# Attention and experts in one kernel: query and key stacks copied within SBUF, and a reordered prologue

### What is the reference?

```python
def attention(x, Wq, Wk, Wv, Wo):            # x: 4 x 1024 x 128
    q, k, v = heads(x @ Wq), heads(x @ Wk), heads(x @ Wv)
    q, k = rope(q), rope(k)                  # t * cos + rotated(t) * sin
    s = where(causal, q @ k.T / sqrt(8), -inf)
    return merge(softmax(s) @ v) @ Wo
def ffn(h, Wr, W1, W2):                      # E = 8 experts, F = 512
    w, i = top_2(softmax(h @ Wr));  w = w / sum(w)
    return sum over the two i: w * (relu(h @ W1[i]) @ W2[i])
x = layernorm(x + attention(x));  out = layernorm(x + ffn(x))
```

### What does the change do?

- The stacks are copied from `parts` to `stq` and `stk` by DMAs within SBUF, 16 for each unit in place of 10 loads; the two DRAM tensors and their stores go. Keys and queries of a unit can be copied at separate steps. For the first two units the sync queue and ScalarE's queue take half of the copies each; the other two are copied during unit 0.
- `stq` has the layout 2 x 1024 instead of 2 x 2 x 512. A shift takes four DMAs instead of two, since the order of the rows in `mparts` follows the new layout.
- x of sequences 1 to 3, Wr and W1, and the blank rows of the experts' tables are fetched or stored during units 0 and 1 (the step IN) and no longer at the start. The cos and sin tables go over ScalarE's queue, and each weight has its own semaphore.
- TensorE multiplies the identity by itself 8 times before x is there, and 4 times before the first projection (`keep_going`). GpSimd makes the last split step of the first keys. The fills of `stk` cover all 128 rows and come early; most constants come after the values are laid out.

```diff
     p = lambda *ms: [("P", 1, 0, m) for m in ms]
     split = lambda which, i: [("G", 1, which, i)]
     return {0: p(0), 1: p(3), 2: p(4), 3: split(1, 0), 5: split(1, 1) + split(1, 2) + p(1), 6: p(2),
-            7: [("SQ", 1, 0, 1)] + split(0, 0), 9: split(0, 1) + split(0, 2), 10: p(5),
-            11: [("SQ", 1, 0, 0), ("SK", 1, 0, 0)]}
+            7: split(0, 0), 8: [("SK", 1, 0, 1), ("SK", 1, 1, 1)], 9: split(0, 1) + split(0, 2), 10: p(5),
+            12: [("SK", 1, 0, 0), ("SK", 1, 1, 0)]}
...
+def both(g):
+    return [("SK", 1, g, which) for which in (1, 0)]
...
-                0: [("SK", 1, 1, 0)], 6: laid(0), 7: laid(1), 8: laid(2), 10: [("SK", 1, 2, 0)]}), late=2))
+                6: laid(0), 7: laid(1), 8: laid(2), 10: both(2)})))
...
-    own = {6: [("SK", 1, 3, 0)], 8: laid(3)}
+    own = {6: both(3), 8: laid(3)}
...
-    steps = [("P", 1, 0, m) for m in (0, 3, 4)] + [("G", 1, 1, i) for i in range(SPLIT_STEPS)] + [("SQ", 1, 0, 1)]
-    steps += [("P", 1, 0, 1), ("P", 1, 0, 2)] + [("G", 1, 0, i) for i in range(SPLIT_STEPS)] + [("SQ", 1, 0, 0)]
-    steps += [("SK", 1, g, 0) for g in range(NG)] + [("P", 1, 0, 5)] + laid(*range(NG))
+    steps = [("P", 1, 0, m) for m in (0, 3, 4)] + [("G", 1, 1, i) for i in range(SPLIT_STEPS)]
+    steps += [("P", 1, 0, 1), ("P", 1, 0, 2)] + [("G", 1, 0, i) for i in range(SPLIT_STEPS)]
+    steps += [("P", 1, 0, 5)] + both(0) + both(1) + laid(*range(NG))
     first, second = maxima_of(1, 0), maxima_of(1, 1)
-    extra = output_steps(1, 0, True)
+    extra = merge(output_steps(1, 0, True), {2: both(2), 9: both(3), 12: [("IN", 0, 0, 0)]})
     steps += first[:M_HALF + LEAD]
     steps += frame(1, 0, first[M_HALF + LEAD:], extra, stop=E_HALF)
     steps += second[:3] + [("MT", 1, 0, 1)] + second[3:LEAD]
     steps += frame(1, 0, second[LEAD:], extra, start=E_HALF)
-    steps += frame(1, 1, maxima_of(1, 2), output_steps(1, 1, False))
+    steps += frame(1, 1, maxima_of(1, 2), merge(output_steps(1, 1, False), {6: [("IN", 0, 0, 1)], 12: [("IN", 0, 0, 2)]}))
...
-        stq = [sb(f"stq{g}", [P, 2, 2, 512]) for g in range(NG)]
+        stq = [sb(f"stq{g}", [P, 2, S]) for g in range(NG)]
...
+        def load_stack(eng, bb, g, which, halves):
+            eng.wait_ge(split_chain, SPLIT_STEPS * (2 * bb + 2 - which))
+            for j in range(2):
+                for a in halves:
+                    h = G * g + 2 * j + a
+                    for r in range(2):
+                        rows = slice(TILE_ROWS * a + 2 * DK * r, TILE_ROWS * a + 2 * DK * (r + 1))
+                        if which:
+                            eng.dma_start(stk[g][rows, j, :], parts[DK * h:DK * h + DK, 1, r:r + 1, :].to_broadcast([DK, 2, S])
+                                          ).then_inc(stack_in[g], 16)
+                        else:
+                            eng.dma_start(stq[g][rows, j, :], parts[DK * h:DK * h + DK, 0, :, :]).then_inc(stack_in[g], 16)
+        def on_two_queues(steps, db, g):
+            return steps is before and g < 2
         @block.sync
         def _(sp):
             xv = x.rearrange("b (t p) d -> p (b t) d", p=P)
             sp.dma_start(xall[:, 0:NT, :], xv[:, 0:NT, :]).then_inc(x_in, 16)
-            for dst, src in ((wq, Wq), (wk, Wk), (wv, Wv), (wo, Wo), (cosT, cos), (sinT, sin)):
+            sp.dma_start(wk[:, :], Wk).then_inc(wk_in, 16)
+            sp.dma_start(wq[:, :], Wq).then_inc(wq_in, 16)
+            for dst, src in ((wv, Wv), (wo, Wo)):
                 sp.dma_start(dst[:, :], src).then_inc(w_in, 16)
-            sp.dma_start(xall[:, NT:, :], xv[:, NT:, :]).then_inc(x_rest_in, 16)
-            sp.dma_start(wr[:, :], Wr).then_inc(wr_in, 16)
-            sp.dma_start(w1s[:, :, :], W1.rearrange("e h f -> h e f")).then_inc(we_in, 16)
-            def store_parts(bb, which):
-                sp.wait_ge(split_chain, SPLIT_STEPS * (2 * bb + 2 - which))
-                for at, part in enumerate(((0, 1), (0, 0, 1, 1))[which]):
-                    sp.dma_start((q_dram, k_dram)[which][bb, :, at], parts[:, which, part, :]).then_inc(parts_out, 16)
-            def load_stack(bb, g):
-                sp.wait_ge(parts_out, PART_STORES * (bb + 1))
-                for a in range(2):
-                    heads = q_dram[bb, G * g:G * g + G].rearrange("(j a) n d s -> a (n d) j s", a=2)[a]
-                    for r in range(2):
-                        rows = slice(TILE_ROWS * a + 2 * DK * r, TILE_ROWS * a + 2 * DK * (r + 1))
-                        for half in range(2):
-                            sp.dma_start(stq[g][rows, half, :, :], heads[:, :, 512 * half:512 * half + 512]
-                                         ).then_inc(stack_in[g], 16)
-                    sp.dma_start(stk[g][TILE_ROWS * a:TILE_ROWS * a + PRODUCT_ROWS, :, :],
-                                 k_dram[bb, G * g:G * g + G].rearrange("(j a) n d s -> a (n d) j s", a=2)[a]
-                                 ).then_inc(stack_in[g], 16)
             def shift_rows(b, n, g, half):
                 s, used = slot_of(b, n)
                 sp.wait_ge(left[s], used + 1)
-                for a in range(2):
-                    row = TILE_ROWS * a + SHIFT_AT
-                    sp.dma_start(stq[g][row:row + 2, half, :, :],
-                                 mrow[16 * a:16 * a + 16, half, :]).then_inc(mrow_in[half], 16)
-            for i in range(2):
-                for t in range(BLANKS):
-                    if i == 0 and t == 0:
-                        sp.wait_ge(consts, N_CONSTS)
-                    at = E * REGION[i] + P * t
-                    sp.dma_start(x_rows[i][at:at + P, :], blank[:, E + t, :]).then_inc(spare_in, 16)
+                for j in range(2):
+                    for a in range(2):
+                        row, at = TILE_ROWS * a + SHIFT_AT, 16 * a + 8 * j
+                        sp.dma_start(stq[g][row:row + 2, j, 512 * half:512 * half + 512],
+                                     mrow[at:at + 8, half, :]).then_inc(mrow_in[half], 16)
+            def bring(m):
+                if m == 0:
+                    sp.dma_start(xall[:, NT:, :], xv[:, NT:, :]).then_inc(x_rest_in, 16)
+                elif m == 1:
+                    sp.dma_start(wr[:, :], Wr).then_inc(wr_in, 16)
+                    sp.dma_start(w1s[:, :, :], W1.rearrange("e h f -> h e f")).then_inc(we_in, 16)
+                else:
+                    sp.wait_ge(consts, N_CONSTS)
+                    for i in range(2):
+                        for t in range(BLANKS):
+                            at = E * REGION[i] + P * t
+                            sp.dma_start(x_rows[i][at:at + P, :], blank[:, E + t, :]).then_inc(spare_in, 16)
...
-                        load_stack(b + db, g)
+                        load_stack(sp, b + db, g, m, (0,) if on_two_queues(steps, db, g) else (0, 1))
...
+            def keep_going(n):
+                for i in range(n):
+                    nc.tensor.matmul(slot[SLOTS - 1][:, 1, P * (i % 4):P * (i % 4) + P], ident[:, :], ident[:, :],
+                                     start=True, stop=True, skip_group_check=True)
+            keep_going(8)
...
+                        if steps is before:
+                            keep_going(4)
                         taken(pe, b, steps, "P", 1, 0, 0)
-                        pe.wait_ge(w_in, 96)
+                        pe.wait_ge(wk_in, 16)
+                    elif m == 4:
+                        pe.wait_ge(wrot, 2)
+                    elif m == 2:
                         pe.wait_ge(wrot, 4)
+                    elif m == 1:
+                        pe.wait_ge(wq_in, 16)
+                    else:
+                        pe.wait_ge(w_in, 32)
...
+            for dst, src in ((cosT, cos), (sinT, sin)):
+                act.dma_start(dst[:, :], src).then_inc(tables_in, 16)
...
+                    if kind == "SK" and on_two_queues(steps, db, g):
+                        act.wait_ge(zeroed[g], 2)
+                        load_stack(act, b + db, g, m, (1,))
...
             def stack_keys(g):
-                for a in range(2):
-                    ones = slice(TILE_ROWS * a + PRODUCT_ROWS, TILE_ROWS * (a + 1))
-                    nc.vector.memset(stk[g][ones, :, :], 1.0).then_inc(zeroed[g], 1)
-            stack_keys(0)
-            dve.wait_ge(w_in, 96)
-            for w, r in ((wq, wqr), (wk, wkr)):
+                nc.vector.memset(stk[g][:, :, :], 1.0).then_inc(zeroed[g], 1)
+            def turned(w, r):
                 pair = w[:, :].rearrange("p (c two) -> p c two", two=2)
                 rot = r[:, :].rearrange("p (c two) -> p c two", two=2)
                 nc.vector.tensor_scalar(rot[:, :, 0], pair[:, :, 1], -1.0, None, ALU.mult).then_inc(wrot, 1)
                 nc.vector.tensor_copy(rot[:, :, 1], pair[:, :, 0]).then_inc(wrot, 1)
+            stack_keys(0)
+            stack_keys(1)
+            dve.wait_ge(wk_in, 16)
+            turned(wk, wkr)
+            dve.wait_ge(wq_in, 16)
+            turned(wq, wqr)
```

(138 more changed lines are left out.)

### What does the profiler show before the change?

How to read it: one execution, slowest core, us unless ns; L and a number is a source line. 1 busy time by engine, 2 the same in 40 slices (tenths; PEclk the granted TensorE clock), 3 DMA queues, 4 the chain that set the end, 5 groups by cost and what they waited for, 6 DMA issues and landing times.

```text
span 841.8 us, 18851 instructions
## 1 busy us (share of the span) xinstructions
PE 720.1 (86%) x7222; PEld 444.5 (53%) x7222; DVE 548.6 (65%) x921; ACT 432.2 (51%) x538; POOL 247.0 (29%) x291
## 2 busy tenths in 40 slices
PE   5056999999998999998999899998998989999780
PEld 3033444444544444454444445454445989999780
DVE  4766876777688676878776667858771536424553
ACT  1002565465655546565553546546577556665440
POOL 8100000400041750004075000405400635776561
PEclk9556999999999999999999979969999999999885
DMA  8691000282200128120012822000402222336422
GB/s 265 216 157 20 2 4 2 74 179 53 53 1 3 45 72 190 52 53 2 4 43 68 193 53 52 2 3 20 135 3 58 75 58 72 98 88 187 115 68 89
DMA packets 50935, 61.58 MB, mean 73 GB/s; under 512 B 7616, under 2 KB 36288, under 8 KB 50848
## 3 DMA queue, kind: packets, MB, share of 16 engines
q1 hardware_dynamic: 46304, 50.99, 24.7%
q0 software_dynamic: 4544, 9.38, 3.1%
HBM read 33.77 MB, written 26.05 MB: 71 GB/s over the span
## 4 chain that ended last, share of the span: by engine, by line
PE 56%; DVE 15%; ACT 7%; DMA 6%; SPq 6%; issue 4%; POOL 3%; ACTq 1%; POOLq 0%
PE opsum L771 13%; PE slot L842 9%; DVE negm L1092 9%; PE slot L920 8%; PE slot L815 7%; ACT probs L1013 5%; PE opsum L935 4%; PE slot L935 4%; SPq L657 3%; DMA q_dram<-parts 2%; SPq L647 2%; PE slot L797 2%; PE slot L859 2%; DMA early<-k_dram 2%; POOL x_rows L1345 2%
## 5 line engine op out<-in xcount | busy, mean ns | idle before, releaser
L1013 ACT ACTIVATE probs<-slot 128x1024 f32<-128x1024 f32 (+1 forms) x320 | 298.1, 938 | 287.1 <-PE slot L853 178.8
L1092 DVE TENSOR_REDUCE negm<-slot 128x2 f32<-128x1024 f32 (+2 forms) x320 | 353.1, 1116 | 103.5 <-PE slot L826 75.1
L771 PE MATMUL opsum<-probs,vaug 128*32 128x256 f32 (+3 forms) x2304 | 183.8, 404 | 2.3 <-ACT probs L1013 2.2
L1362 POOL DMA_INDIRECT y_rows<-xT,xins x78 | 81.7, 1047 | 111.7 <-DVE xT L1152 99.9
L815 PE MATMUL slot<-early,stq 62*128 62x512 f32 (+3 forms) x384 | 79.5, 442 | 35.9 <-issue 25.6
L842 PE MATMUL slot<-stq,early 64*128 64x512 f32 (+3 forms) x384 | 79.4, 437 | 15.9 <-DMA stq<-mrow 8.1
L920 PE MATMUL slot<-xinT,parts 128*128 128x128 f32 x624 | 85.7, 282 | 0.2 <-issue 0.2
L920 PEld LDWEIGHTS slot<-xinT,parts 128*128 128x128 f32 x624 | 78.6, 197 | 1.5 <-DVE xinT L1140 1.0
L815 PE MATMUL slot<-stk,stq 62*128 62x512 f32 (+3 forms) x384 | 74.3, 414 | 5.8 <-DVE negm L1092 4.9
L842 PE MATMUL slot<-stq,stk 64*128 64x512 f32 (+3 forms) x384 | 78.0, 432 | 1.4 <-ACT probs L1013 0.5
L771 PEld LDWEIGHTS opsum<-probs,vaug 128*32 128x32 f32 x2304 | 49.9, 109 | 54.1 <-issue 39.7
(11 more groups left out here) (171 smaller groups left out, 783.7 us busy)
## 6 DMA issues: line engine op xcount, KB each, us to landing
k_dram<-parts SPq DMA_DIRECT2D x16, 512.0 KB, 5.6
stq<-q_dram SPq DMA_DIRECT2D x128, 64.0 KB, 3.6
xins<-x_rows SPq DMA_DIRECT2D x78, 65.0 KB, 1.8
q_dram<-parts SPq DMA_DIRECT2D x8, 512.0 KB, 6.1
early<-k_dram SPq DMA_DIRECT2D x16, 256.0 KB, 5.0
stk<-k_dram SPq DMA_DIRECT2D x16, 256.0 KB, 4.2
yk<-y_rows SPq DMA_DIRECT2D x6, 512.0 KB, 5.1
w1s<-in_L_ffn_W_dram SPq DMA_DIRECT2D x1, 2048.0 KB, 9.2
```

The source lines that it names most:

```text
L771: mm = nc.tensor.matmul(opsum[half][32 * h:32 * h + 32, 512 - w + first:512 - w + last], vaug[g][:, j, h, :], probs[k % RING][:, bank, col ...
L1013: nc.scalar.activation(probs[m % RING][:, :, 0:wide], slot[s][:, :, 0:wide], ACT.Exp, scale=SCALE).then_inc(left[s], 1)
L1092: nc.vector.tensor_reduce(dst, src, AX.X, ALU.max, negate=True).then_inc(left[s], 1)
L1362: nc.gpsimd.indirect_dma_start(y_rows, bass.IndirectOffsetOnAxis(ap=xin[k % XB][:, D:D + 1].bitcast(U32), axis=0), y[k % YB], None).then_i ...
```

### What were the times without the change?

| what | before |
|---|---|
| median of 3 runs | 842.08 us |
| the profiled execution: time, span in the trace | 843.59 us, 841.8 us |
| mean granted TensorE clock | 0.928 |
| busy: TensorE, VectorE, ScalarE, GpSimd | 720.1, 548.6, 432.2, 247.0 us |
| from 0 to 28 us: TensorE busy, granted clock, DMA share | 12.93 us, 0.94, 0.74 |
| from 28 to 47 us: the same | 0.01 us, 0.50, 0.85 |
| from 47 to 90 us: the same | 30.94 us, 0.62, 0.47 |
| from 90 to 250 us: the same | 149.17 us, 0.99, 0.21 |
| DMAs into `stq`, issue to landing: shortest, median, longest | 2.1, 3.6, 10.5 us |

### What was expected?

The prediction took the start as bound by one chain without overlap, and TensorE as over 90% busy afterwards. Gains of 20 us (first score matmul) and 5 us (shift) made 842 - 25 = 817 us, 8 times in 10 between 808 and 829.

### What happened to the run time?

Change in run time: +0.9%.

The kernel did not become faster: 849.04 us (median of 4, 846.39 to 851.09) against 841.44 us (median of 4) for the kernel before, measured beside it, a ratio of 1.009 with a 95% interval of 1.0046 to 1.0134. That is slightly slower, by about 1%; in 13 other runs the kernel before took 839.08 to 851.41 us, so that the missing gain is far clearer than the small loss. The prediction said 817 us, between 808 and 829.

A forecast was written before the change was run, and what follows sets the result against it.

The forecast's parts named there:

- The start: Up to the first exponential's scores, where nothing overlaps: 20 us from an earlier first score matmul, 5 from the shift wait.
- the first score matmul: At the start: at about 27 us instead of 47.0, 20 us earlier, after four loads per queue issued in 1.74 us.
- The stores through DRAM: At the start, between the split and the loads from DRAM: these stores, 11.6 us, vanish.
- The split queries: At the start: ready near 21.7 us instead of 26.6, with 5 us taken for earlier weights, GpSimd's split step and clock.
- The shift: Last shift wait at the start: 10.9 us from row copy to matmul becomes 5.4 to 6, 5 us more gained.
- I take nothing for them: Sync queue in the body: 16 stack copies instead of 10 and four issues per shift instead of two cost nothing.
- The way to slower that was named: In every unit: the longer shift on the path would add 39 us, giving 856 us; chance of slower 0.04.

### Why was the prediction wrong?

It forecast 817 us, 25 us faster; the kernel took 849.04 us, against 841.44 us before. The start did become 20 us shorter. The main cause of the outcome: at each of the three boundaries between the sequences, the key copies of the next sequence's units 0 and 1 (a unit is four heads of a sequence), 13.1 us of issue in one queue, stood ahead of unit 0's query copies, and TensorE waited 22.4 us in all for these, where it had waited 6.1 us for stacks before. The three units with these waits became 17.3 us longer. With the copies of unit 1 alone moved behind them the kernel took 811.97 us, these waits 2.5 us, and the same three units 28.0 us less than after the change.

- **The start: right in kind, too large.** The prediction put the first score matmul at 27 us and the whole gain at 25 us. The stores through DRAM did vanish, but the matmul came at 33.4 us. The split queries were there at 23.7 instead of 21.7; the queues were still issuing key copies, and ScalarE's queue began the query copies at 24.78; its four took 4.73 us to issue where the prediction took 1.74, the figure of loads from DRAM. The shift took 3.9 us from the end of the row's copy to the matmul, less than the 5.4 to 6 expected. So the first score matmul gained 13.6 us instead of 20, and the shift 7.0 instead of 5: 20.6 us at the first E step (scores, exponential, product with the values), of which 20.0 were still there 156 us into the kernel.
- **"I take nothing for them": the step that failed.** The prediction saw that a unit has 16 copies instead of 10, and put their cost at nothing since the sync queue is mostly idle in the body. An average of a queue says nothing of the stretch in which something waits for it. Sixteen copies of keys at 0.82 us stood ahead of the eight of queries, and at the first boundary TensorE began 7.3 us after it was ready. Together with the missing lag (next point) that cost 17.3 us in the three units with the waits, nearly all of the 20.0 us of the start.
- **What was not read in the diff.** The change took out a lag of two E steps that left TensorE work ahead of the next sequence's first maximum step, the one that waits. With the lag alone put back the kernel took 835.57 us, and the waits were still 16.3 us: a part of the loss, not its main cause. With 811.97 us against 835.57, the order counts for more.
- **The way to slower that was named.** The prediction feared the longer shift of four DMAs, 39 us over 16 units. It was waited for once, for 1.1 us. The queue was the right one, the DMAs in it were not: the copies were.
- **The price of a copy.** When each copy was cut in two of half the size, 32 key copies in the body took 23.45 us, so that a price near 0.7 us per DMA holds on one queue, and the kernel took 910.18 us. At the start, with two queues, the same cut moved the first score matmul by only 0.6 us (34.0 for 33.4): there the number of DMAs is not what sets the time.

Against the kernel before, the start gave 20.0 us, the three units with the waits took 17.3, the units between them 6.0 and the tail 1.5, which makes the 4.8 us between the two spans, 846.6 and 841.8. The waits thus show why the gain is gone. The 6.0 us (7.0 more of busy time at a lower clock, 1.0 less of idle time) fell in units where no stack is waited for, and their cause stays open.

The 811.97 us with the copies moved lie within the 808 to 829 us that were forecast, but not by the forecast's sum: the start gave 20.4 us and not 25, and the boundaries between the sequences, which the sum left out, became faster than before the change.

### What carries over to other kernels?

Where a load is replaced by a copy, take the time of an issue from a DMA of the same kind, not from the load: here the shift rows' 0.61 us, a copy within SBUF, stood in the trace before and was nearer to the 0.67 to 0.82 us of the stack copies than the 0.43 us of the loads. A queue that is idle on average still has a stretch in which its order is on the path: list what stands ahead of the transfer for which the bottleneck engine waits, and what of it nobody needs yet. And look at the clock beside a stall of TensorE: in the three units with the waits, 19.9 us less waiting came with 28.0 us less time, 19.5 of it idle time and 8.5 busy time at a clock of 1.00 instead of 0.80 to 0.91.

### What did the runs show that was not expected?

The clock did not follow the length of the waits. The table splits the stretch from unit 2 to unit 15 at the 17th exponential of each unit: length, busy time of TensorE (us) and granted clock in the three units with a wait for stacks, length and busy time in all the others, and the three waits together. The same matmuls run in each row.

| kernel | to unit 3 | to unit 7 | to unit 11 | the others | waits |
|---|---|---|---|---|---|
| before | 33.2, 30.62, 0.95 | 34.0, 30.57, 0.95 | 37.8, 33.47, 0.86 | 359.1, 332.84 | 6.1 |
| after | 39.5, 30.66, 0.91 | 39.6, 30.66, 0.91 | 43.2, 34.40, 0.80 | 365.1, 339.81 | 22.4 |
| the lag put back | 38.4, 32.17, 0.87 | 37.9, 31.21, 0.91 | 39.3, 31.70, 0.87 | 358.2, 331.50 | 16.3 |
| unit 1's copies moved | 31.0, 29.06, 1.00 | 31.6, 29.09, 1.00 | 31.7, 29.03, 1.00 | 360.3, 333.17 | 2.5 |

In the three units TensorE was busy for 94.7 to 95.7 us with waits of 6.1, 16.3 or 22.4 us in all, and for 87.2 us with 2.5. So the busy time there was 8 us longer already with the short waits of the kernel before, and hardly grew with the long ones. In the other units it varies by 8.3 us with no stack waited for: in units 4 to 6 the clock was 1.00 before the change, 0.96 after it, and 0.96 with the copies moved too, where the wait just before was 0.4 us. Each row is one execution, and what lowers the clock there no run here shows.

The Trainium skill, "TensorE: Matmul & The Clock Gate", in "What's actually happening", calls 1.2 GHz the level of the idle engine and 2.4 GHz that of the busy one. The trace agrees: the mean clock was 0.59 in 3.5 us within a wait, and 1.00 from 147 to 157 us, when TensorE was busy all the time.

A second queue did not double the rate of the copies. One queue took 0.82 us for a key copy; two at the start took 1.08 us each at the same time, or 0.54 us for a copy: 1.5 times as fast, not twice.
